# A routed-expert stage in float32: who splits the next stage's weights

## The chip, the cores and the metric

One of the eight cores of a Trainium2 chip runs the whole kernel. The metric is device time in microseconds (us). A core has these engines: TensorE (PE; its weight loads are listed as PEld), VectorE (DVE), ScalarE (ACT), GpSimd (POOL) and SyncE (SP), which here only issues transfers. GpSimd issues the indirect transfers (gathers and scatters).

## The reference

A feed-forward layer with routed experts, an attention layer, and the same feed-forward layer again, each on a layer-normalised input and added to x. There are 4096 tokens of width 512 in float32.

```python
x = x + 0.5 * _L0_ffn_ref(_layernorm(x), gate_w, bias, w_gate, w_up, w_down, sg, su, sd)
x = x + _L0_attn_ref(_layernorm(x), wq, wk, wv, wo, gq, gk)
x = x + 0.5 * _L0_ffn_ref(_layernorm(x), gate_w, bias, w_gate, w_up, w_down, sg, su, sd)
```

In the feed-forward layer a router picks 6 of 32 experts for each token, and an expert takes at most 192 tokens:

```python
g = jnp.einsum('ech,eih->eci', xb, w_gate)
u = jnp.einsum('ech,eih->eci', xb, w_up)
inter = jax.nn.silu(g) * u
yb = jnp.einsum('eci,ehi->ech', inter, w_down)
```

A shared expert runs on all tokens beside them. Attention projects with `wq`, `wk`, `wv` (together 512x768) and `wo` (512x512).

## The kernel before, in words

**Split numbers.** To reach float32 accuracy in matmuls of the type fp32r, every operand is kept as two parts: `hi`, a rounded copy, and `lo = x - hi`. ScalarE makes the copies, VectorE subtracts. Weights are split the same way after they are loaded.

**Stages.** `build_program` runs `ffn(0, ...)`, `attention(...)`, `ffn(1, ...)`. An `ffn` is `front` (norm, router, shared expert, lists of slots) and then `routed_experts`, which the change touches. It is called with n = 0 and n = 1.

**An expert step.** The 32 experts are worked in steps; expert e has buffers u = e % 2, and i = e // 2. All engines work from their own program and meet at semaphores:

- SP loads the weights of expert e + 2 (1.5 MB) into `raw[u]` when the last third of expert e has been split (`lo_ready`).
- GpSimd gathers the 192 token rows of an expert into `xg[u]` (two indirect transfers of 96 rows, `gather_next`) and adds its output rows into `acc` in memory (two indirect transfers, `scatter`). A scatter waits for the output (`y_ready`) and until the scatter before it has landed (`added`); then it also frees an output buffer for ScalarE (`y_free`).
- TensorE transposes the gathered rows, computes gate and up of one expert, then the down product of the one before.
- ScalarE, in `step(i, u)`: copies the transposed tokens (`turn`), splits a third of the next expert's weights (`split(..., 0)`), unloads the gate, splits the second third, silu, unloads up, makes the `hi` of the inner product, scales the output of the previous expert (`weigh`), splits the last third.
- VectorE follows with the subtractions (`turn`, `split`, `split_inner`), the sums of partial gate and up results, and silu times up. At the end of `turn` it copies the indices of a later gather and signals `col_done`, on which `gather_next` waits.

**Attention weights.** During the first expert stage (n = 0) the attention weights are loaded and split too, in ten chunks of 128x512 float32 (six of `w_qkv`, four of `w_out`), through the six staging buffers `xs`. SP loads the first six at the stage's start and the other four later, when a buffer has been split (`att_split`). ScalarE makes `hi` (L1002) and VectorE `lo` (L1083), in `split_chunk`, one chunk after each of ten steps. For that the first ten of these steps are written out in the programs of ScalarE and VectorE; the rest run in a hardware loop (`Fori`). With n = 1 there are no chunks, and all of them run in the loop.

Lines that matter: L947 copy of a third of the weights, L1032 its subtraction, L1039 the subtraction for the transposed tokens (it reads PSUM), L1049 and L1053 the sums of gate and up (they read PSUM), L1058 silu times up, L1063 the inner `lo`, L965 silu, L899 gather, L910 scatter. Two lines of `front` are GpSimd's: L353 clips the shared expert's inner values (one tensor input), L356 subtracts for their `lo`. L564 to L599 there are VectorE's routing arithmetic. L1519 is GpSimd's normalisation in attention.

Of the kernel before, what the change touches and what calls it, by code (L numbers as in the profile page):

```python
# [7 lines left out]
F32 = mybir.dt.float32  # L8
# [4 lines left out]
ALU = mybir.AluOpType  # L13
ACT = mybir.ActivationFunctionType
# [7 lines left out]
E, TOPK, FF = 32, 6, 256  # L22
# [9 lines left out]
XS = 6  # L32
# [63 lines left out]
def own_semaphore(nc, k, name):  # L96

    k.ffn_semaphores.append(nc.alloc_semaphore(name=name))
    return k.ffn_semaphores[-1]
# [720 lines left out]
def routed_experts(nc, a, k, n, htab, acc, slots, raw, xs, w_loaded, y_stored):  # L820

    with ExitStack() as ctx:
        sb = lambda name, shape, dt: ctx.enter_context(nc.sbuf_tensor(f"{name}{n}", shape, dt))
        pb = lambda name: ctx.enter_context(nc.psum_tensor(f"{name}{n}", [P, 512], F32))
        sem = lambda name: own_semaphore(nc, k, f"{name}{n}")
# [29 lines left out]
        d_ready, y_ready = sem("e_d_ready"), sem("e_y_ready")  # L855
        part = lambda t, c, m: t[:, 2 * c:2 * c + 2, m, :]
        if n == 0:
            att_loaded, att_hi, att_split = ([sem(f"e_att_loaded{u}_") for u in range(XS)], sem("e_att_hi"),
                                              sem("e_att_split"))
            cut = lambda ap, c: ap.rearrange("p k c -> p (k c)")[:, c * D:(c + 1) * D]  # L860
            attention_chunks = [tuple(cut(ap, c) for ap in (hi[:, :, :], lo[:, :, :], from_))
                                for hi, lo, from_, size in ((k.wqkv_hi, k.wqkv_lo, a["w_qkv"], WQKV),
                                                            (k.wo_hi, k.wo_lo, a["w_out"], H * D))
                                for c in range(size // D)]
# [4 lines left out]
        with nc.Block() as block:  # L869

            @block.sync
            def _(sp):
                if n == 0:
                    for c, (hi, lo, from_) in enumerate(attention_chunks):
                        if c < XS:
                            sp.wait_ge(y_stored[c], 16 * ((NT - 1 - c) // XS + 1))
                            sp.dma_start(xs[c][:, :], from_).then_inc(att_loaded[c], 16)
                for i in range(E // 4):
                    for u in range(2):
                        e = 2 * i + u  # L880
                        sp.wait_ge(lo_ready, 3 * e + 3)
                        sp.dma_start(raw[u][:, :], a["w_experts"][e + 2, :, :]).then_inc(w_loaded[u], 16)
                        if n == 0 and XS <= e - 1 + XS - 1 < len(attention_chunks):
                            c = e - 1 + XS - 1
                            sp.wait_ge(att_split, c - XS + 1)
                            sp.dma_start(xs[c % XS][:, :], attention_chunks[c][2]).then_inc(att_loaded[c % XS], 16)
                with sp.Fori(E // 4, E // 2 - 1) as i:
                    for u in range(2):
                        e = 2 * i + u
                        sp.wait_ge(lo_ready, 3 * e + 3)  # L890
                        sp.dma_start(raw[u][:, :], a["w_experts"][bass.ds(e + 2, 1), :, :].rearrange("o p c -> p (o c)")).then_inc(w_loaded[u], 16)

            @block.gpsimd
            def _(pool):
                pool.sem_inc(y_free, 2)

                def gather(u):
                    for q in range(2):
                        pool.indirect_dma_start(xg[u][q][:, :], None, htab,  # L899
                                                bass.IndirectOffsetOnAxis(ap=gather_idx[u][:, q:q + 1], axis=0)).then_inc(gathered[u], 16)  # L900

                def scatter(i, u, first=False):
                    e = 2 * i + u
                    pool.wait_ge(y_ready, 2 * e + 2 + 2)
                    if not first:
                        pool.wait_ge(added, 32 * e)
                        pool.sem_inc(y_free, 1)
                    pool.sem_inc(seen, 1)  # L908
                    for q in range(2):
                        pool.indirect_dma_start(acc, bass.IndirectOffsetOnAxis(ap=add_idx[u][:, q:q + 1], axis=0),  # L910
                                                y[u][q][:, :], None, compute_op=ALU.add).then_inc(added, 16)

                def gather_next(i, u):
                    pool.wait_ge(col_done, 2 * i + u + 1)
                    pool.sem_inc(seen, 1)
                    gather(u)

                for u in range(2):
                    pool.tensor_copy(gather_idx[u][:, :], slots[:, 2 * u:2 * u + 2])
                pool.drain()  # L920
                gather(0)
                gather(1)
                gather_next(0, 0)
                gather_next(0, 1)
                for u in range(XS):
                    pool.wait_ge(y_stored[u], 16 * ((NT - 1 - u) // XS + 1))
                gather_next(1, 0)
                scatter(0, 0, first=True)
                gather_next(1, 1)
                scatter(0, 1)  # L930
                with pool.Fori(2, E // 2 - 1) as i:
                    for u in range(2):
                        gather_next(i, u)
                        scatter(i - 1, u)
                for i in (E // 2 - 2, E // 2 - 1):
                    for u in range(2):
                        scatter(i, u)
                pool.wait_ge(added, 32 * E)

            @block.scalar  # L940
            def _(act):
# [7 lines left out]
                def turn(i, u):  # L949
                    e = 2 * i + u  # L950
                    for c in range(2):
                        act.wait_ge(t_ready, 2 * e + c + 1)
                        act.activation(part(xt[u], c, 0), turned(c), ACT.Copy).then_inc(t_hi, 1)
# [28 lines left out]
                def step(i, u, ahead=True, behind=True):  # L982
                    ni, nu = (i, 1) if u == 0 else (i + 1, 0)
                    pi = i if u == 1 else i - 1
                    if ahead:
                        turn(ni, nu)
                        split(ni, nu, 0)
                    unload_gate(i, u)
                    if ahead:
                        split(ni, nu, 1)  # L990
                    gate(i, u)
                    unload_up(i, u)
                    split_inner(i, u)
                    if behind:
                        weigh(pi, nu)
                    if ahead:
                        split(ni, nu, 2)

                def split_chunk(c):
                    hi, lo, from_ = attention_chunks[c]  # L1000
                    act.wait_ge(att_loaded[c % XS], 16 * (c // XS) + 16)
                    act.activation(hi, xs[c % XS][:, :], ACT.Copy).then_inc(att_hi, 1)  # L1002

                split(0, 0, 0)
                split(0, 0, 1)
                turn(0, 0)
                split(0, 0, 2)
                step(0, 0, behind=False)
                pairs = len(attention_chunks) // 2 if n == 0 else 0
                for i in range(pairs):  # L1010
                    step(i, 1)
                    split_chunk(2 * i)
                    step(i + 1, 0)
                    split_chunk(2 * i + 1)
                with act.Fori(pairs, E // 2 - 1) as i:
                    step(i, 1)
                    step(i + 1, 0)
                step(E // 2 - 1, 1, ahead=False)
# [3 lines left out]
            def _(dve):  # L1022
# [43 lines left out]
                def step(i, u, ahead=True):  # L1066
                    ni, nu = (i, 1) if u == 0 else (i + 1, 0)
                    if ahead:
                        turn(ni, nu)
                        split(ni, nu, 0)  # L1070
                    add_gate(i, u)
                    if ahead:
                        split(ni, nu, 1)
                    add_up(i, u)
                    gate(i, u)
                    split_inner(i, u)
                    if ahead:
                        split(ni, nu, 2)

                def split_chunk(c):  # L1080
                    hi, lo, from_ = attention_chunks[c]
                    dve.wait_ge(att_hi, c + 1)
                    dve.tensor_tensor(lo, xs[c % XS][:, :], hi.bitcast(F32), ALU.subtract).then_inc(att_split, 1)  # L1083

                split(0, 0, 0)
                split(0, 0, 1)
                turn(0, 0)
                split(0, 0, 2)
                step(0, 0)
                pairs = len(attention_chunks) // 2 if n == 0 else 0  # L1090
                for i in range(pairs):
                    step(i, 1)
                    split_chunk(2 * i)
                    step(i + 1, 0)
                    split_chunk(2 * i + 1)
                with dve.Fori(pairs, E // 2 - 1) as i:
                    step(i, 1)
                    step(i + 1, 0)
                step(E // 2 - 1, 1, ahead=False)
# [669 lines left out]
```

## Time and profile before

| | |
|---|---|
| median of 3 runs | 1691.99 us (1688.28 to 1696.8) |
| the profiled execution | 1691.99 us |
| its span | 1690.2 us |
| mean granted clock of TensorE | 0.962 |
| first expert stage | about 218 to 540 us |
| attention | about 550 to 1170 us |
| second expert stage | about 1370 to 1690 us |

The profile shows one execution. A span is the time between the first and the last instruction. "Busy" counts instructions at work; an idle time is given with what ended it. Where two engines compete for something inside the chip, the wait is part of an instruction's duration.

### The profile page before, as it was taken

Reading aid. Unit: us, or ns where it says so; the run is one execution under the profiler, and the core shown is the slowest. Engines: PE = TensorE matmul, PEld = TensorE weight load, DVE = VectorE, ACT = ScalarE, POOL = GpSimd, SP = SyncE. Lnnn points to the kernel's source line nnn. Section 1 sums busy time; section 2 is a strip of 40 time slices with the busy share of each in tenths; the row PEclk is TensorE's granted clock in tenths of the full one; section 3 lists DMA queues with packets and bytes.
Section 4 is the critical chain, followed back from the end, with each engine's and each line's share of the span. In section 5 each row is a group of like instructions: output and inputs, shape, how many; then the busy total and the mean of one; then the engine's idle time right before and its main releaser. Section 6 shows DMA issues by size and latency. Waiting matters only on the chain. (4 is left out here: it accounts for less than half of the span.)

```text
span 1690.2 us, 26016 instructions
## 1 busy us (share of the span) xinstructions
PE 1483.3 (88%) x8434; PEld 1232.9 (73%) x8436; DVE 1112.2 (66%) x2284; ACT 1028.2 (61%) x2108; POOL 767.1 (45%) x659
## 2 busy tenths in 40 slices
PE   5999969899994589999999999995999869999994
PEld 4877758777773477887887887774887758778773
DVE  4659857777773256666666675664649857777773
ACT  5762447777773266666667666753762537777773
POOL 0123235555653475666556556420113225556563
PEclk9999979999998789999999999997999989999998
DMA  7736358889994111111111110115655448999994
GB/s 268 239 128 205 107 187 267 253 256 259 266 253 79 64 39 51 38 38 63 38 44 45 63 38 32 32 38 179 212 175 158 139 152 255 269 255 266 268 258 72
DMA packets 94599, 255.57 MB, mean 151 GB/s; under 512 B 19153, under 2 KB 20113, under 8 KB 86193
## 3 DMA queue, kind: packets, MB, share of 16 engines
q1 hardware_dynamic: 71984, 202.58, 35.8%
q0 software_dynamic: 22528, 51.92, 14.4%
q8 instruction: 45, 0.74, 0.2%
q14 instruction: 42, 0.34, 0.1%
HBM read 185.70 MB, written 68.76 MB: 151 GB/s over the span
## 5 line engine op out<-in xcount | busy, mean ns | idle before, releaser
L1032 DVE TENSOR_TENSOR e_w_lo<-e_raw,e_w_hi 128x1024 fp32r<-128x1024 f32 x192 | 233.6, 1218 | 108.7 <-ACT e_w_hi L947 100.5
L947 ACT ACTIVATE e_w_hi<-e_raw 128x1024 fp32r<-128x1024 f32 x192 | 202.6, 1056 | 29.2 <-PEq L270 20.8
L1548 POOL TENSOR_SCALAR t_prob<-t_prob,t_inv 128x128 f32<-128x128 f32 (+7 forms) x128 | 112.0, 875 | 221.7 <-DVE t_inv L1455 221.7
L1122 PE MATMUL e_ps_gate<-e_xt,e_w_hi 128*128 128x384 f32 x512 | 161.3, 378 | 38.6 <-DVE e_w_lo L1032 38.5
L899 POOL DMA_INDIRECT e_xg<-htab,e_gather_idx x128 | 140.0, 1093 | 63.5 <-issue 39.3
L910 POOL DMA_INDIRECT x_after_ffn<-e_y,e_add_idx x64 | 104.4, 1631 | 114.8 <-DMA x_after_ffn<-e_y,e_add_idx 92.1
L910 POOL DMA_INDIRECT out<-e_y,e_add_idx x64 | 104.7, 1637 | 104.3 <-DMA out<-e_y,e_add_idx 83.8
L1122 PE MATMUL e_ps_up<-e_xt,e_w_hi 128*128 128x384 f32 x512 | 151.8, 361 | 0.0
L353 POOL TENSOR_SCALAR d_inter<-d_inter 128x512 f32<-128x512 f32 x32 | 26.5, 827 | 267.8 <-DVE d_inter L518 267.6
L1350 ACT ACTIVATE t_prob<-a_wide,t_neg_max,a_q_scale 128x128 f32<-128x128 f32 (+7 forms) x128 | 106.5, 832 | 54.0 <-DVE t_neg_max L1449 53.8
L1122 PEld LDWEIGHTS e_ps_gate<-e_xt,e_w_hi 128*128 128x128 f32 x512 | 99.0, 193 | 48.6 <-issue 28.9
L1123 PE MATMUL e_ps_gate<-e_xt,e_w_lo 128*128 128x192 f32 x512 | 131.3, 256 | 0.0
L1123 PE MATMUL e_ps_up<-e_xt,e_w_lo 128*128 128x192 f32 x512 | 129.4, 253 | 0.0
L1357 ACT ACTIVATE t_pt<-a_bank 128x512 fp32r<-128x512 f32 x144 | 84.1, 597 | 67.7 <-PE a_bank L1625 67.5
L1460 DVE TENSOR_TENSOR t_pt<-a_bank,t_pt 128x512 fp32r<-128x512 f32 x144 | 96.1, 683 | 43.1 <-ACT t_pt L1357 42.6
L87 PE MATMUL e_ps_down<-e_w_hi,e_in_hi 128*96 128x512 f32 x256 | 101.1, 395 | 2.9 <-ACT e_y L979 2.9
L89 PE MATMUL e_ps_down<-e_w_hi,e_in_lo 128*96 128x512 f32 x256 | 101.5, 396 | 0.0
L1123 PEld LDWEIGHTS e_ps_gate<-e_xt,e_w_lo 128*128 128x128 f32 x512 | 100.4, 196 | 0.0
L88 PE MATMUL e_ps_down<-e_w_lo,e_in_hi 128*96 128x512 f32 x256 | 100.2, 392 | 0.0
L1123 PEld LDWEIGHTS e_ps_up<-e_xt,e_w_lo 128*128 128x128 f32 x512 | 98.0, 191 | 0.0
L1447 DVE TENSOR_REDUCE t_top<-a_wide 128x1 f32<-128x128 f32 (+7 forms) x128 | 95.5, 746 | 1.8 <-PE a_wide L1617 1.6
L1122 PEld LDWEIGHTS e_ps_up<-e_xt,e_w_hi 128*128 128x128 f32 x512 | 96.4, 188 | 0.0
(222 smaller groups left out, 4476.9 us busy)
## 6 DMA issues: line engine op xcount, KB each, us to landing
e_raw<-in_w_experts SPq DMA_DIRECT2D x64, 1536.0 KB
htab<-d_h SPq DMA_DIRECT2D x16, 1024.0 KB, 5.3
d_x<-in_x SPq DMA_DIRECT2D x16, 512.0 KB, 6.8
d_xs<-in_x SPq DMA_DIRECT2D x32, 256.0 KB, 3.5
x_after_ffn<-d_xs SPq DMA_DIRECT2D x32, 256.0 KB, 3.2
q_x<-x_after_ffn SPq DMA_DIRECT2D x32, 256.0 KB, 3.1
t_res<-x_after_ffn SPq DMA_DIRECT2D x32, 256.0 KB, 2.6
x_after_attention<-t_res SPq DMA_DIRECT2D x32, 256.0 KB, 2.0
```

The costliest lines, as they stand in the source:

```text
L87: pe.matmul(out, wh, mh, start=first, stop=False)
L88: pe.matmul(out, wh, ml, start=False, stop=False)
L89: return pe.matmul(out, wl, mh, start=False, stop=last)
L899: pool.indirect_dma_start(xg[u][q][:, :], None, htab, bass.IndirectOffsetOnAxis(ap=gather_idx[u][:, q:q + 1], axis=0)).then_inc(gathered[u ...
L910: pool.indirect_dma_start(acc, bass.IndirectOffsetOnAxis(ap=add_idx[u][:, q:q + 1], axis=0), y[u][q][:, :], None, compute_op=ALU.add).then ...
L947: act.activation(w_hi[u][:, cols], raw[u][:, cols], ACT.Copy).then_inc(hi_ready, 1)
L1032: dve.tensor_tensor(w_lo[u][:, cols], raw[u][:, cols], w_hi[u][:, cols].bitcast(F32), ALU.subtract).then_inc(lo_ready, 1)
L1122: pe.matmul(out, w[0][:, c, cols], xt[u][:, c, :, :], start=c == 0, stop=False)
L1123: got = pe.matmul(out[:, 0:CAP], w[1][:, c, cols], xt[u][:, c, 0, :], start=False, stop=c == KB - 1)
L1350: act.activation(prob[:, u, 0:width(i)], ps_s[i % 2][:, 0:width(i)], ACT.Exp, scale=q_scale[:, i // H % QSLOTS, i % H:i % H + 1], bias=neg ...
L1460: dve.tensor_tensor(pt[1][g % 3][:, :], bank("prob", T, c)[:, :], pt[0][g % 3][:, :].bitcast(F32), ALU.subtract).then_inc(p_lo, 1)
L1548: pool.tensor_scalar(prob[:, u, 0:width(i)], prob[:, u, 0:width(i)], inv[:, u:u + 1], 1.0, ALU.mult, ALU.mult).then_inc(p_ready, 1)
```

## The change

The ten chunks are split on GpSimd in place of ScalarE and VectorE: copy, a drain, then the subtraction, all in `split_chunk` of GpSimd's program. They stand in steps e = 4 to 13, between a gather and a scatter. GpSimd's steps of this stretch are written out, and those of ScalarE and VectorE go back into the loop. SP asks for the last four chunks at e = 5 to 8 where it was e = 2 to 5. The semaphore `att_hi` goes. With n = 1 the program does what it did.

```diff
-                        if n == 0 and XS <= e - 1 + XS - 1 < len(attention_chunks):
-                            c = e - 1 + XS - 1
+                        if n == 0 and XS <= e - 4 + XS - 1 < len(attention_chunks):
+                            c = e - 4 + XS - 1
                             sp.wait_ge(att_split, c - XS + 1)
                             sp.dma_start(xs[c % XS][:, :], attention_chunks[c][2]).then_inc(att_loaded[c % XS], 16)
...
+                def split_chunk(c):
+                    hi, lo, from_ = attention_chunks[c]
+                    pool.wait_ge(att_loaded[c % XS], 16 * (c // XS) + 16)
+                    pool.tensor_copy(hi, xs[c % XS][:, :])
+                    pool.drain()
+                    pool.tensor_tensor(lo, xs[c % XS][:, :], hi.bitcast(F32), ALU.subtract).then_inc(att_split, 1)
...
-                with pool.Fori(2, E // 2 - 1) as i:
+                chunks = len(attention_chunks) if n == 0 else 0
+                for e in range(4, 4 + chunks):
+                    gather_next(e // 2, e % 2)
+                    split_chunk(e - 4)
+                    scatter(e // 2 - 1, e % 2)
+                with pool.Fori((4 + chunks) // 2, E // 2 - 1) as i:
                     for u in range(2):
                         gather_next(i, u)
                         scatter(i - 1, u)
...
-                def split_chunk(c):
-                    hi, lo, from_ = attention_chunks[c]
-                    act.wait_ge(att_loaded[c % XS], 16 * (c // XS) + 16)
-                    act.activation(hi, xs[c % XS][:, :], ACT.Copy).then_inc(att_hi, 1)
-
...
-                pairs = len(attention_chunks) // 2 if n == 0 else 0
-                for i in range(pairs):
-                    step(i, 1)
-                    split_chunk(2 * i)
-                    step(i + 1, 0)
-                    split_chunk(2 * i + 1)
-                with act.Fori(pairs, E // 2 - 1) as i:
+                with act.Fori(0, E // 2 - 1) as i:
                     step(i, 1)
                     step(i + 1, 0)
...
-                def split_chunk(c):
-                    hi, lo, from_ = attention_chunks[c]
-                    dve.wait_ge(att_hi, c + 1)
-                    dve.tensor_tensor(lo, xs[c % XS][:, :], hi.bitcast(F32), ALU.subtract).then_inc(att_split, 1)
-
...
-                with dve.Fori(pairs, E // 2 - 1) as i:
+                with dve.Fori(0, E // 2 - 1) as i:
```

## Rows read from the trace of the kernel before

**Rows 1.** The page: busy time by engine, and DMA tenths in 40 slices.
```profile
PE 1483.3 (88%) x8434; PEld 1232.9 (73%) x8436; DVE 1112.2 (66%) x2284; ACT 1028.2 (61%) x2108; POOL 767.1 (45%) x659
...
DMA  7736358889994111111111110115655448999994
```

**Rows 2.** ScalarE's timeline, both expert stages (start, duration, what).
```profile
247.46 0.51 ACT L965 ACTIVATE e_silu<-e_gate_sum 128x384 f32<-128x384 f32 x1
...
343.72 0.52 ACT L965 ACTIVATE e_silu<-e_gate_sum 128x384 f32<-128x384 f32 x1 [1.07 <-DVE e_gate_sum L1049]
...
1512.30 0.52 ACT L965 ACTIVATE e_silu<-e_gate_sum 128x384 f32<-128x384 f32 x1 [0.99 <-DVE e_gate_sum L1049]
...
1521.27 0.53 ACT L965 ACTIVATE e_silu<-e_gate_sum 128x384 f32<-128x384 f32 x1 [0.85 <-DVE e_gate_sum L1049]
```

**Rows 3.** VectorE's timeline of one step with a chunk.
```profile
300.83 1.23 DVE L1032 TENSOR_TENSOR e_w_lo<-e_raw,e_w_hi 128x1024 fp32r<-128x1024 f32 x1 [1.63 <-ACT e_w_hi L947]
301.97 0.69 DVE L1083 TENSOR_TENSOR wqkv_lo<-d_xs,wqkv_hi 128x512 fp32r<-128x512 f32 x1
302.57 1.01 DVE L1039 TENSOR_TENSOR e_xt<-e_ps_t,e_xt 128x384 fp32r<-128x384 f32 x2
...
303.69 1.22 DVE L1032 TENSOR_TENSOR e_w_lo<-e_raw,e_w_hi 128x1024 fp32r<-128x1024 f32 x1
...
305.30 1.21 DVE L1032 TENSOR_TENSOR e_w_lo<-e_raw,e_w_hi 128x1024 fp32r<-128x1024 f32 x1
...
308.21 0.56 DVE L1063 TENSOR_TENSOR e_in_lo<-e_inter,e_in_hi 128x384 fp32r<-128x384 f32 x1 [0.59 <-ACT e_in_hi L970]
310.40 1.23 DVE L1032 TENSOR_TENSOR e_w_lo<-e_raw,e_w_hi 128x1024 fp32r<-128x1024 f32 x1 [1.63 <-ACT e_w_hi L947]
```

**Rows 4.** GpSimd's timeline of the same step.
```profile
302.44 1.55 POOL L910 DMA_INDIRECT x_after_ffn<-e_y,e_add_idx  x1 [3.25 <-DMA x_after_ffn<-e_y,e_add_idx]
304.30 1.93 POOL L910 DMA_INDIRECT x_after_ffn<-e_y,e_add_idx  x1 [0.31 <-issue]
306.53 0.96 POOL L899 DMA_INDIRECT e_xg<-htab,e_gather_idx  x1 [0.30 <-issue]
307.80 0.97 POOL L899 DMA_INDIRECT e_xg<-htab,e_gather_idx  x1 [0.30 <-issue]
311.93 1.64 POOL L910 DMA_INDIRECT x_after_ffn<-e_y,e_add_idx  x1 [3.16 <-DMA x_after_ffn<-e_y,e_add_idx]
```

**Rows 5.** GpSimd's lines L353, L356, L1519: duration in ns, min/median/max.
```profile
L353 POOL TENSOR_SCALAR d_inter<-d_inter x32: 612/617/1706, 36.1 to 1358.1; 128x512 f32<-128x512 f32 x32
...
L356 POOL TENSOR_TENSOR d_in_lo<-d_inter,d_in_hi x32: 1262/1293/3150, 37.4 to 1359.4; 128x512 fp32r<-128x512 f32 x32
...
L1519 POOL TENSOR_SCALAR q_h<-q_x,q_mv,q_rstd x32: 2060/2076/2088, 559.2 to 1038.8; 128x512 f32<-128x512 f32 x32
```

**Rows 6.** Timelines of GpSimd and VectorE in the front stage, two encounters.
```profile
116.14 1.29 POOL L356 TENSOR_TENSOR d_in_lo<-d_inter,d_in_hi 128x512 fp32r<-128x512 f32 x1 [2.49 <-ACT d_in_hi L418]
...
116.17 2.34 DVE L566 SCALAR_TENSOR_TENSOR r_t<-r_t,r_t 128x1024 f32<-128x1024 f32 x1
...
123.17 1.52 POOL L353 TENSOR_SCALAR d_inter<-d_inter 128x512 f32<-128x512 f32 x1 [5.73 <-DVE d_inter L518]
...
123.00 1.22 DVE L576 TENSOR_TENSOR r_t<-r_score,r_bias 128x1024 f32<-128x1024 f32 x1
```

**Rows 7.** Timelines of GpSimd and VectorE in one step of the second expert stage.
```profile
1525.77 0.96 POOL L899 DMA_INDIRECT e_xg<-htab,e_gather_idx  x1 [0.30 <-issue]
...
1526.27 1.22 DVE L1032 TENSOR_TENSOR e_w_lo<-e_raw,e_w_hi 128x1024 fp32r<-128x1024 f32 x1 [1.63 <-ACT e_w_hi L947]
...
1528.53 1.22 DVE L1032 TENSOR_TENSOR e_w_lo<-e_raw,e_w_hi 128x1024 fp32r<-128x1024 f32 x1
```

**Rows 8.** Waits of 350 to 505 us: engine, for whom, total us, times, longest.
```profile
ACT e_w_hi L947 <- DMA e_raw<-in_w_experts: 4.2, 4, 1.1
PE e_ps_t L1111 <- DMA e_xg<-htab,e_gather_idx: 4.1, 4, 1.1
```

More of the change, by code:

```diff
@@ L857, in routed_experts @@
         if n == 0:
-            att_loaded, att_hi, att_split = ([sem(f"e_att_loaded{u}_") for u in range(XS)], sem("e_att_hi"),
-                                              sem("e_att_split"))
+            att_loaded, att_split = [sem(f"e_att_loaded{u}_") for u in range(XS)], sem("e_att_split")
             cut = lambda ap, c: ap.rearrange("p k c -> p (k c)")[:, c * D:(c + 1) * D]
@@ L1089, in _ @@
                 step(0, 0)
[L1090 to L1095, printed above, removed]
-                with dve.Fori(pairs, E // 2 - 1) as i:
+                with dve.Fori(0, E // 2 - 1) as i:
                     step(i, 1)
```

## The prediction

> **What bounds the kernel now.** I read the page first: TensorE is busy 88% of the span, VectorE 66%, ScalarE 61%, GpSimd 45%, and the row of tenths for DMA shows two stages near full (slices 7 to 12 and 34 to 39) [rows 1]. Those are the two expert stages, and the change touches only the first. Shares don't say what one expert costs, so I took the timeline of each engine there. ScalarE's silu (L965) runs once an expert. It starts at 247.46 us and, ten experts on, at 343.72; in the middle of the second expert stage, which has no attention chunks, two follow each other by 8.97 us [rows 2]. VectorE's timeline gives a chunk step from its own last third of a weight split (L1032 at 300.83) to the next (310.40): 9.57 us [rows 3]. So a step with a chunk costs 0.60 us more than a step without.
>
> Why 0.60: the chunk's subtraction (L1083) starts 1.14 us after L1032, and L1039 0.60 us after that [rows 3]. From there VectorE runs without a gap to 307.6. Before the next L1032 it idles 1.63 us for ScalarE's copy L947, and ScalarE in turn idled for VectorE's results: one loop passes through both. Time put into VectorE between these L1032s lengthens the step one for one. ScalarE's own 0.62 us of the chunk lies beside VectorE's and is no second cost. GpSimd in the same step issues two scatters and two gathers, 302.44 to 308.77, and then waits 3.16 us for the scatters to land [rows 4]. That wait is where the change puts its work.
>
> **The change, part by part.**
>
> *Removed from ScalarE and VectorE:* ten copies and ten subtractions. Ten chunks by 0.60 us [rows 2, 3] is -6.0 us. The first of the ten steps was longer for another reason (start of the stage); that stays.
>
> *Removed: unrolling on these two engines, added: unrolling on GpSimd.* The loop form of steps exists in the trace already, in the 8.97 us pair [rows 2]; no branch shows in it. I price it at nothing; what hides GpSimd's is its 3.16 us wait.
>
> *Added to GpSimd, per chunk:* a one-input copy of 128x512 and a two-input subtraction of 128x512 with fp32r output. The subtraction is the very form of L356: median 1.29 us, up to 3.15 where it was contended. The copy is not in the trace at this size; nearest is L353, one input, 128x512, constant operands: 0.61 us at least, 0.62 in the median. From above, L1519, 128x512 with two per-partition operands, takes 2.07 us [rows 5]. I take 0.61, since a copy has no per-partition operand. A gap of 0.30 us stands ahead of each GpSimd DMA [rows 4]; I take it ahead of the copy too, and half of it (0 to 0.30 as bounds) for the drain. Sum: 0.30 + 0.61 + 0.15 + 1.29 = 2.35 us, and 0.30 more to the scatter. 2.65 is under the 3.16 us wait: on GpSimd itself it is hidden. Its whole step becomes 6.33 + 2.65 = 8.98 us, against a step of about 9.6.
>
> *What isn't hidden: VectorE is held up.* The front stage shows it both ways [rows 6]. GpSimd's L356 starts at 116.14; VectorE's L566 with two SBUF inputs starts at 116.17 and lasts 2.34 us, that is, 1.26 us until L356 is through and then about its 1.1 to 1.2 of work. At 123.00 VectorE's L576 came first, and GpSimd's L353 took 1.52 in place of 0.61, ending 0.5 after L576. So the one that starts second waits for the whole of the first. VectorE's L1032, L1058 and L1063 all have two SBUF inputs; L1039, L1049 and L1053 read PSUM.
>
> Now the place. Call S the natural start of L1032's last third. GpSimd's second gather ends at 308.77, S is 310.40: -1.63 [rows 3, 4]. Copy -1.33 to -0.72, drain, subtraction -0.57 to +0.72. VectorE wants S and gets S + 0.72. With the bounds of the drain this is 0.57 to 0.87. The delay reaches the step in full, by the loop above. In the next round the phase returns: the scatter waits behind VectorE's next L1032 as it does now, the second gather again ends some 1.6 ahead of S.
>
> There is a second phase, as in the second stage: the gather ends at 1526.73, S is 1526.27, so +0.46 [rows 7]. The copy is then held by L1032 to +1.22 and ends at +1.83, the subtraction runs from +1.98 to +3.27, and the next L1032, due at +2.26 (1528.53), is 1.01 late. Steps in which the scatter comes late fall into this phase. Nothing excludes either, so I take the middle, 0.86 us a chunk: +8.6 us.
>
> The Trainium skill, "SBUF — State Buffer", section "SBUF: two separate sides", speaks against the change by the same mechanism: the port pair of VectorE and GpSimd is locked for a whole instruction. The two encounters agree [rows 6]. The skill's "GPSIMD Engine Reference", section 3.1, puts two-input work at about 2.5 cycles an element as a floor, an estimate of 1.07 us for 512 elements at 1.2 GHz. By it each delay would be 0.22 us less, and the sum 2.2 us lower; the 1.29 of [rows 5] decides.
>
> *Moved: four chunk loads on SP's queue,* from beside expert loads e = 2 to 5 to e = 5 to 8. Each now waits for a GpSimd chunk: chunk 0 is done near 273 us, and SP asks for it at e = 5, about 283, so SP does not stall and the expert load behind it isn't late. Needed by GpSimd more than 30 us later. Cost nothing; if the cover went, SP would hold back the next 1.5 MB expert load.
>
> **Sum:** 1691.99 - 6.0 + 8.6 = 1694.6 us. The profiled execution's 1691.99 is also the median of the three runs.
>
> **Rivals.**
>
> *Hidden altogether.* If GpSimd's work fell into VectorE's free stretches (1.6 us before S, 1.0 us after it), or the two did not exclude each other, steps would be 8.97. For it: 2.65 fits in 3.16. Against: the encounters [rows 6], and 1.29 us doesn't fit in 1.04. But at 8.97 the DMA begins to bind: in the loop without chunks ScalarE waited four times for weights and TensorE four times for gathers, about 1 us each [rows 8]. One such stretch of about 0.6 more comes with ten faster steps. 1691.99 - 6.0 + 0.6 = 1686.6.
>
> *GpSimd becomes the bound (slower).* If the copy costs L1519's 2.07 us, GpSimd's step is 6.33 + 2.65 + 1.46 = 10.44, and the scatters, so the gathers, so TensorE's transposes slip with it. Ten steps of 10.44 for ten of 9.57 give +8.7: 1700.7 us. It decides from the point where GpSimd's sum passes the step of about 9.7, 0.7 us above my figure; one wait of 1.22 behind an L1032 could do that also. Against: L353's 0.61.
>
> *Late weights.* VectorE's later L1032 also frees the raw weights later, so the next load is issued 0.7 later. With steps of 9.7 there is slack over the 9.0 or so at which such waits appear [rows 8]; if it bites, four stretches of 1.1: 1699.
>
> **How the numbers follow.** Forecast 0.55, with its own range 1690 to 1698; hidden, or largely, 0.2; GpSimd bound 0.15; late weights or other 0.1. The runs of before spread over 0.5%, about what can be told from no change, so I count 8.5 us as the border. Faster by more needs over 8.5 and only 6.0 is there to take: 0.06, for what I have not seen. Slower by more: most of GpSimd bound and a little of the rest, 0.14. Within: 0.80. The range runs from the hidden case to the GpSimd-bound one, 1686 to 1701.
>
> **What the profile would show.** Right: no chunk work on ScalarE and VectorE; ten GpSimd copies of 0.6 (more when held) and ten subtractions of 1.3; VectorE's L1032 from about 270 to 365 us with many of 1.9 to 2.3 us in place of 1.22; silu to silu 9.6 to 10.0 in these steps; the wait ahead of the scatter down from 3.2 to under 1. From e = 14 on, and in attention and the second stage, all as before. Wrong: L1032 unchanged at 1.22 and steps of 8.97 (hidden), or copies of 2 us and scatters with no wait ahead of them for ten steps with y waiting (GpSimd bound). A gather phase that differs from both would move the size of the delay, between 0 and 1.3 us a chunk.

## The result, and the profile after

The changed kernel takes 1747.04 us in the median of four runs (1742.22 to 1751.76), the kernel before 1693.78 in the same comparison: a ratio of 1.0337, 95% interval 1.0295 to 1.0379. It is slower by 53 us. I had forecast 1694.6 and a range up to 1701. The profiled execution took 1754.33 us, more than any of the four; its span is 1752.5.

The page of the changed kernel, the lines that answer to [rows 1], with the granted clock between them:

```profile
PE 1508.2 (86%) x8434; PEld 1255.1 (72%) x8436; DVE 1113.4 (64%) x2274; ACT 1027.8 (59%) x2098; POOL 788.7 (45%) x679
...
PEclk9999979888999779999999999998999989999998
DMA  7745467656898410111111111103664447999994
```

GpSimd is busy for 22 us more and VectorE for no less, though ten subtractions left it; nothing there is 50 us. The loss shows in the tenths: in slices 7 to 10 the DMA engines fall from 8 and 9 to between 5 and 7, and in slices 8 to 10 the granted clock is 8 tenths where TensorE has less to do (before, 9 in all three: `PEclk9999979999998789999999999997999989999998`). SP starts attention's first load (`a_cos`) at 604.14 us, where before it was 549.53. So 54.6 of the 62.3 us by which the span grew arise before attention; the other 7.7 were not followed up, and the medians are only 53 us apart. GpSimd's scatters of experts 1 and 12 start 155.2 us apart, before 105.0: these eleven steps, ten of them with a chunk, hold 50 us of it.

GpSimd's timeline of one such step (start, duration, what, idle time before). It answers to [rows 4]:

```profile
297.83 1.47 POOL L898 DMA_INDIRECT e_xg<-htab,e_gather_idx  x1 [0.30 <-issue]
299.61 1.29 POOL L898 DMA_INDIRECT e_xg<-htab,e_gather_idx  x1 [0.30 <-issue]
300.89 0.88 POOL L915 CAST wqkv_hi<-d_xs 128x512 fp32r<-128x512 f32 x1
307.38 1.26 POOL L917 TENSOR_TENSOR wqkv_lo<-d_xs,wqkv_hi 128x512 fp32r<-128x512 f32 x1 [5.61 <-issue]
308.81 1.48 POOL L909 DMA_INDIRECT x_after_ffn<-e_y,e_add_idx  x1 [0.16 <-issue]
310.59 1.98 POOL L909 DMA_INDIRECT x_after_ffn<-e_y,e_add_idx  x1 [0.31 <-issue]
312.88 1.47 POOL L898 DMA_INDIRECT e_xg<-htab,e_gather_idx  x1 [0.30 <-issue]
```

From gather to gather it is 15.05 us, and the rows fill it: nothing is left over but 5.61 us between copy and subtraction. There stands only the drain. The four issues take 6.22 us together, where [rows 4] has 5.41. The copy (0.88) and the subtraction (1.26) are near what I had priced (0.61 and 1.29). The wait for the scatter to land, 3.16 in [rows 4], is gone. TensorE's and ScalarE's timelines of the same step say what the drain ends with, and who pays:

```profile
307.22 1.54 PE L1100 MATMUL e_ps_t<-ident,e_xg 96*128 96x96 f32 x8 [4.90 <-DMA e_xg<-htab,e_gather_idx]
```
```profile
307.53 0.20 ACT L987 ACTIVATE e_add_idx<-slots 96x2 uint32 x1 [5.67 <-POOLq L906]
```

TensorE starts to transpose at 307.22, released by the landing of the gathers; 0.16 us later GpSimd's subtraction starts. ScalarE waited 5.67 us for the output buffer (`y_free`), which GpSimd's program frees after it has issued the subtraction. The same pair of starts recurs, 292.25 and 292.42, 321.81 and 321.98: in nine of the ten steps TensorE waits for the gathers, and the subtraction starts 0.16 or 0.17 us after it does. (In the first, TensorE had not come to wait.) For all ten chunks:

```profile
L917 POOL TENSOR_TENSOR wqkv_lo<-d_xs,wqkv_hi x6: 1265/1270/1282, 276.8 to 351.4; 128x512 fp32r<-128x512 f32 x6
L917 POOL TENSOR_TENSOR wo_lo<-d_xs,wo_hi x4: 1265/1269/1282, 365.3 to 407.0; 128x512 fp32r<-128x512 f32 x4
its engine sat idle before it (us, times) until:
  issue: 49.3, 10
```

49.3 us in ten waits, 4.93 each, from 3.79 to 6.67. Two stretches of the window table (length, busy us of PE, PEld, DVE, ACT, POOL, then granted clock, DMA share, GB/s):

```profile
320.00:360.00 40.00, 28.45 (x147) 25.99 (x148) 18.90 (x33) 20.17 (x35) 24.16 (x18) 0.79 0.58 159
...
460.00:500.00 40.00, 39.10 (x251) 34.41 (x251) 29.28 (x52) 28.91 (x52) 22.64 (x17) 1.00 0.82 232
```

The first lies among the steps with a chunk. There the kernel before has a clock of 1.00 and a DMA share of 0.86.

### The profile page after: what moved, and what is told of

It is laid out like the page before. It is cut to its first block and busy times, and to the rows that moved or that the text cites. A ratio compares the mean times of both kernels' runs of the same rounds, so it can differ in the third digit from the quotient of the medians.

```text
span 1752.5 us, 26196 instructions
## 1 busy us (share of the span) xinstructions
PE 1508.2 (86%) x8434; PEld 1255.1 (72%) x8436; DVE 1113.4 (64%) x2274; ACT 1027.8 (59%) x2098; POOL 788.7 (45%) x679
## 5 line engine op out<-in xcount | busy, mean ns | idle before, releaser
L1111 PE MATMUL e_ps_gate<-e_xt,e_w_hi 128*128 128x384 f32 x512 | 177.9, 407 | 20.3 <-DVE e_w_lo L1032 20.1
L898 POOL DMA_INDIRECT e_xg<-htab,e_gather_idx x128 | 146.5, 1145 | 65.0 <-issue 39.0
L353 POOL TENSOR_SCALAR d_inter<-d_inter 128x512 f32<-128x512 f32 x32 | 26.2, 818 | 268.8 <-DVE d_inter L518 268.7
L1100 PE MATMUL e_ps_t<-ident,e_xg 96*128 96x96 f32 x512 | 63.2, 274 | 91.3 <-DMA e_xg<-htab,e_gather_idx 90.7
L1112 PE MATMUL e_ps_gate<-e_xt,e_w_lo 128*128 128x192 f32 x512 | 138.6, 271 | 0.0
L1100 PEld LDWEIGHTS e_ps_t<-ident,e_xg 96*128 96x128 f32 x512 | 53.9, 157 | 111.1 <-issue 84.4
L1111 PEld LDWEIGHTS e_ps_gate<-e_xt,e_w_hi 128*128 128x128 f32 x512 | 108.9, 213 | 27.3 <-issue 15.2
L1112 PEld LDWEIGHTS e_ps_gate<-e_xt,e_w_lo 128*128 128x128 f32 x512 | 110.2, 215 | 0.0
L1112 PEld LDWEIGHTS e_ps_up<-e_xt,e_w_lo 128*128 128x128 f32 x512 | 98.7, 193 | 0.0
```

The costliest lines, as they stand in the source:

```text
L898: pool.indirect_dma_start(xg[u][q][:, :], None, htab, bass.IndirectOffsetOnAxis(ap=gather_idx[u][:, q:q + 1], axis=0)).then_inc(gathered[u ...
L1100: got = pe.transpose(ps_t[c][:, at:at + HALF], xg[u][q][:, (2 * c + b) * P:(2 * c + b + 1) * P], k.ident[0:HALF, 0:HALF])
L1111: pe.matmul(out, w[0][:, c, cols], xt[u][:, c, :, :], start=c == 0, stop=False)
L1112: got = pe.matmul(out[:, 0:CAP], w[1][:, c, cols], xt[u][:, c, 0, :], start=False, stop=c == KB - 1)
```

## The experiments

The theory after the result ("drain"): GpSimd's drain ends only when the indirect transfers in flight have landed, and scatter, output buffer and next gather queue behind it. The rival ("contention"): elementwise work on GpSimd, and the port that it shares with VectorE (the mutual waits of [rows 6]), lengthen the steps. All times are medians; "before" is the kernel before on the same chip in the same comparison.

| kernel | us | before | ratio, 95% interval |
|---|---|---|---|
| semaphore in place of the drain | 1696.59 | 1694.74 | 1.0014, 0.9997 to 1.0031 |
| before, drain between gather and scatter | 1757.69 | 1694.74 | 1.0385, 1.0329 to 1.0441 |
| before, drain behind the scatter | 1710.89 | 1694.74 | 1.0101, 1.0065 to 1.0137 |
| copy on ScalarE, subtraction on GpSimd | 1695.34 | 1694.74 | 1.0014, 0.9998 to 1.0030 |
| before, explicit wait for the gathers | 1744.57 | 1695.74 | three of four runs 1743.87 to 1754.0, one 1699.91 |
| subtraction when VectorE is through | 1691.17 | 1695.74 | 0.9971, 0.9961 to 0.9982 |
| the same in halves, twenty steps | 1691.59 | 1695.74 | 0.9977, 0.9960 to 0.9994 |
| before, drains in five steps only | 1763.84 | 1695.74 | three of four runs 1763.0 to 1768.38, one 1694.96 |
| before, one drain | 1695.91 | 1693.82 | 1.0015, 1.0001 to 1.0029 |
| before, explicit wait for the scatter | 1710.42 | 1693.82 | 1.0092, 1.0071 to 1.0112 |

**A semaphore in place of the drain.**

```diff
-                    pool.tensor_copy(hi, xs[c % XS][:, :])
-                    pool.drain()
+                    pool.tensor_copy(hi, xs[c % XS][:, :]).then_inc(att_hi, 1)
+                    pool.wait_ge(att_hi, c + 1)
```

> The changed kernel with a semaphore in place of GpSimd's drain: the copy signals, the subtraction waits for that. Theory 'drain' (in the changed kernel the drain ends only when the two gathers issued just ahead of it have landed, and everything on GpSimd queues behind that): the waits of 4 to 6.7 us between copy and subtraction go, steps come back to 9.0 to 10.0 us, and the time is 1688 to 1700 us. Rival 'contention' (GpSimd's elementwise work and the shared port are what lengthen the steps): steps stay near 14 us and the time over 1735. My own forecast of before, 1694.6, is the sum for this kernel if the theory 'drain' is the whole story.

1696.59 us, a ratio of 1.0014. The whole loss hangs on this one instruction; "contention" as the cause of the 53 us falls. What is left of the change is near what I had summed, though the ratio's interval also holds 1. GpSimd's and VectorE's timelines in one step of this kernel:

```profile
309.78 0.96 POOL L899 DMA_INDIRECT e_xg<-htab,e_gather_idx  x1 [0.30 <-issue]
310.75 1.53 POOL L916 CAST wqkv_hi<-d_xs 128x512 fp32r<-128x512 f32 x1
312.36 1.29 POOL L918 TENSOR_TENSOR wqkv_lo<-d_xs,wqkv_hi 128x512 fp32r<-128x512 f32 x1
```
```profile
310.27 1.54 DVE L1033 TENSOR_TENSOR e_w_lo<-e_raw,e_w_hi 128x1024 fp32r<-128x1024 f32 x1 [1.63 <-ACT e_w_hi L959]
...
312.78 0.89 DVE L1046 COPY e_gather_idx<-slots 96x2 uint32 x1
313.59 1.21 DVE L1033 TENSOR_TENSOR e_w_lo<-e_raw,e_w_hi 128x1024 fp32r<-128x1024 f32 x1
```

This is the second phase of the prediction: the gather ends 0.47 us after S, the copy is held to 1.53, and the next L1033 comes at S + 3.32 where 2.26 is its place [rows 7], 1.06 late. The delay lies elsewhere than I had said: 0.31 us of it in the L1033 at S, which took 1.54 though it was listed ahead of the copy, and 0.74 in VectorE's small copy of the indices (L1046), which took 0.89 and ended with GpSimd's subtraction, where a step of the first phase shows it with 0.15. Subtraction follows copy by the semaphore within 0.08 us. From silu to silu, the first three steps are of the other phase (9.42, 9.63, 9.43 us), the next seven take 10.03 to 10.06. Together 98.7 us against 89.7 at 8.97: 9.0 us of delay, where I had 8.6.

**A bare drain in the kernel before.** Chunks stay on ScalarE and VectorE; GpSimd's ten steps are written out:

```diff
+                for e in range(4, 4 + chunks):
+                    gather_next(e // 2, e % 2)
+                    pool.drain()
+                    scatter(e // 2 - 1, e % 2)
```

> The kernel before, chunks left on ScalarE and VectorE, with nothing but a drain added on GpSimd between gather and scatter in the ten steps e = 4 to 13 (written out, as in the changed kernel). Theory 'drain': the scatter now waits for the gathers to land, steps of 12.5 to 14 us, 1725 to 1745 us in all. Rival 'contention': a drain with no elementwise work ahead of it costs under 0.3 us, all of it in the wait for the scatter: 1690 to 1695 us.

1757.69 us, more than the changed kernel itself. So the drain needs no elementwise work beside it. I had expected 1745 at most, and the course was other than I had thought. At first the drain costs nothing: it takes the place of the wait for the scatter, and steps stay at 9.6 us from silu to silu. From about 330 us on the scatters start 12 to 15 us apart, and 11.5 to 12 us apart to the end of the stage, long after the last drain. GpSimd, ScalarE and TensorE there:

```profile
463.47 1.47 POOL L910 DMA_INDIRECT x_after_ffn<-e_y,e_add_idx  x1 [4.12 <-DMA x_after_ffn<-e_y,e_add_idx]
465.24 2.47 POOL L910 DMA_INDIRECT x_after_ffn<-e_y,e_add_idx  x1 [0.30 <-issue]
468.02 1.46 POOL L899 DMA_INDIRECT e_xg<-htab,e_gather_idx  x1 [0.30 <-issue]
469.78 0.96 POOL L899 DMA_INDIRECT e_xg<-htab,e_gather_idx  x1 [0.30 <-issue]
475.00 1.47 POOL L910 DMA_INDIRECT x_after_ffn<-e_y,e_add_idx  x1 [4.26 <-DMA x_after_ffn<-e_y,e_add_idx]
```
```profile
462.74 0.20 ACT L981 ACTIVATE e_add_idx<-slots 96x2 uint32 x1 [2.54 <-POOLq L907]
```
```profile
463.88 1.54 PE L1116 MATMUL e_ps_t<-ident,e_xg 96*128 96x96 f32 x8 [3.58 <-DMA e_xg<-htab,e_gather_idx]
```

No drain is left in these rows. Each scatter waits for the one before to land, ScalarE waits for the scatter to free its buffer, and TensorE for the gather that stands behind the scatter. I read this as a ring in which the landings are exposed. In the kernel before GpSimd waits for landings too, 31.0 us in ten waits from 290 to 380 us, but in that stretch neither ScalarE waits for a buffer nor TensorE for a gather: the ring turns beside the steps.

**The drain behind the scatter, and explicit waits.** Three kernels, each the kernel before with one of these three lines in the ten steps:

```diff
                     gather_next(e // 2, e % 2)
+                    pool.wait_ge(gathered[e % 2], 32 * (e // 2 + 2))   # explicit wait for the gathers
                     scatter(e // 2 - 1, e % 2)
+                    pool.drain()                                       # drain behind the scatter
+                    pool.wait_ge(added, 32 * (e - 1))                  # explicit wait for the scatter
```

> As the kernel before this in the list, but the drain stands behind the scatter and ahead of the next gather. If the drain waits for every indirect transfer in flight, the gathers are issued only when the scatter has landed (some 5 to 6 us after its issue): steps of 12 us or more, 1715 to 1745 us. If it waits for gathers only (transfers that write this engine's memory side), those have mostly landed by then: within 5 us of before. Rival 'contention': as before, 1690 to 1695.

> The kernel before with no drain, but with an explicit wait of GpSimd between gather and scatter (e = 4 to 13) until the gathers just issued have landed. If a drain of GpSimd is nothing else than such a wait, this kernel does what the one with a drain in that place did: 1745 to 1770 us, with the same two spells (steps of 9.6 first, then 11 to 13.5 us to the end of the stage). Rival: the drain waits for more than the landing (all of GpSimd's queue and rings, the earlier scatter too), or costs something of its own; then this one is at least 15 us faster, 1695 to 1740.

> The kernel before with an explicit wait of GpSimd, behind the scatter and ahead of the next gather (e = 4 to 13), until the scatter just issued has landed, and no drain. If a drain waits for scatters too, and for nothing else of weight, this one repeats the run with the drain in that place: 1705 to 1716 us. If the drain there did less, or something of its own, it differs by over 8 us.

The drain behind the scatter gives 1710.89 us and the explicit wait in its place 1710.42: the same. The drain ahead of the scatter gives 1757.69 and the wait for the gathers 1744.57, with one run at 1699.91; its profiled execution repeats both spells, 9.6 us from silu to silu and then scatters 15.1 us and later 11.5 to 13.3 apart. The run at 1699.91 never fell into the second, it seems, but it has no trace. The median lies between the two ranges that I had set (from 1745, or to 1740). Even without that run the explicit wait stands at 1743.87 to 1754.0 against the drain's 1749.27 to 1767.32, so for the gathers these runs don't show that the two cost the same. Behind the scatter the next gather waits 4.18 us with the drain and 4.40 with the wait, in one step of each:

```profile
299.18 1.44 POOL L910 DMA_INDIRECT x_after_ffn<-e_y,e_add_idx  x1 [0.30 <-issue]
304.81 0.96 POOL L899 DMA_INDIRECT e_xg<-htab,e_gather_idx  x1 [4.18 <-issue]
...
307.34 1.78 POOL L910 DMA_INDIRECT x_after_ffn<-e_y,e_add_idx  x1 [0.30 <-issue]
```
```profile
285.57 0.96 POOL L899 DMA_INDIRECT e_xg<-htab,e_gather_idx  x1 [4.40 <-DMA x_after_ffn<-e_y,e_add_idx]
```

(First the drain, then the wait.) With the drain, the scatter after that gather starts at once (0.30), so the earlier scatter had landed. GpSimd's drain waits for scatters as for gathers, and behind the scatter it is, within what these runs resolve, nothing more than that wait. I had expected 1715 at least behind the scatter. It costs less there, I take it, since by the order of the programs a gather has about two steps until TensorE asks for it; no run tests this.

**Fewer drains.**

> The kernel before with the bare drain between gather and scatter in only five steps (e = 4 to 8). In the run with ten drains the first six left the steps at 9.6 us, and the slow steps of 11 to 13.5 us then lasted to the end of the stage, ten steps after the last drain. If slow steps begin only after enough drains have pushed the scatters back, this one stays at 1693 to 1698 us. If a single late scatter is enough to bring the slow steps, which then hold themselves up, it is at 1720 us or more.

> The kernel before with a single bare drain on GpSimd, between gather and scatter at e = 6. A drain itself is worth at most one landing, some 6 us. If the slow steps of 11 to 13.5 us hold themselves up once a scatter has come too late, part or all of the runs are at 1740 to 1780 us, in two heaps. If they need the drains to repeat, all are at 1693 to 1702.

```diff
-                    pool.drain()
+                    if e < 4 + 5:      # the other kernel: if e == 6
+                        pool.drain()
```

One drain: 1692.89 to 1700.19 us, no run far off. Five: 1763 to 1768 in three runs and 1694.96 in one. So one late scatter is made up again, and several can tip the stage into the slow ring, which then holds itself. How many it takes is not shown: from silu to silu the slow steps begin at 283 us with five drains, at the second of them, and at 336 with ten, at the seventh. In both traces, and in that of the explicit wait, a scatter that waits 7.9 to 8.4 us for its output (`e_y`) stands at the start of the slow spell. In the profiled execution with five, scatters are still 11.5 to 12 us apart twenty steps after the last drain. Why the changed kernel leaves the ring at about 430 us (its steps go 13.9, 12.2, 10.6, 9.5) and these don't is open.

**Copy on ScalarE, subtraction on GpSimd.**

Against the changed kernel, in GpSimd's `split_chunk`; ScalarE gets its own `split_chunk` back, as before:

```diff
-                    pool.wait_ge(att_loaded[c % XS], 16 * (c // XS) + 16)
-                    pool.tensor_copy(hi, xs[c % XS][:, :])
-                    pool.drain()
+                    pool.wait_ge(att_hi, c + 1)
                     pool.tensor_tensor(lo, xs[c % XS][:, :], hi.bitcast(F32), ALU.subtract).then_inc(att_split, 1)
```

> The copy of each chunk stays on ScalarE, only the subtraction goes to GpSimd, between gather and scatter; no drain is needed, since the copy comes from another engine. Theory 'drain': 1686 to 1698 us; VectorE's steps lose their 0.60 and are held up by at most one GpSimd subtraction of 1.27 (VectorE's L1032 shows single runs of up to 2.5 us). Rival 'contention': one of the two GpSimd instructions remains, so about half of the loss, over 1715 us.

1695.34 us, against "contention" again. Its steps alternate: 8.97 where the subtraction falls ahead of S, 10.64 (once 10.11) where it falls behind it. VectorE and GpSimd in a step of the second kind:

```profile
298.73 2.89 DVE L1042 TENSOR_TENSOR e_w_lo<-e_raw,e_w_hi 128x1024 fp32r<-128x1024 f32 x1 [1.63 <-ACT e_w_hi L957]
```
```profile
299.23 1.30 POOL L916 TENSOR_TENSOR wqkv_lo<-d_xs,wqkv_hi 128x512 fp32r<-128x512 f32 x1
```

VectorE is listed first and still ends 1.1 us after GpSimd: 1.67 us longer than its 1.22. By the listed starts that is not the order of [rows 6].

**Placing the subtraction.** If the port sets what is left, waiting for VectorE should pay. Against the kernel just shown:

```diff
                     gather_next(e // 2, e % 2)
+                    pool.wait_ge(lo_ready, 3 * e + 3)
                     split_chunk(e - 4)
```

> Copy on ScalarE, subtraction on GpSimd, and GpSimd waits with it until VectorE's last third of the split is through (lo_ready), so that it starts in the 1.04 us in which VectorE reads PSUM. Theory 'port': 1.29 us in a gap of 1.04, so VectorE's next L1032 is late by 0.25 to 0.4 in every one of the ten steps (9.2 to 9.4 us each, against 9.57 before and 8.97 or 10.64 with the subtraction unplaced): 1689 to 1693 us, a ratio of 0.997 to 1.000. Rival: the later scatter costs more than the port gives back, 1695 or more, with steps over 9.6.

> As the kernel before this, but each subtraction is cut into two halves of 256 columns, one in each of twenty steps (e = 4 to 23), each started when VectorE's last third is through. Theory 'port': half a subtraction, about 0.65 us, fits the 1.04 us gap, so VectorE is not held up at all and the steps take 8.97 us, with a stretch of about 0.6 to 1 us now and then where weights or gathers are late: 1686 to 1690 us, a ratio of 0.995 to 0.998. Rival: waiting on VectorE in twenty steps makes scatters and gathers late, 1692 or more.

In the second kernel SP also asks for the last four chunks later, at e = 8, 10, 12 and 14. Both kernels are a little faster than the kernel before: the ratios are 0.9971 (0.9961 to 0.9982) and 0.9977 (0.9960 to 0.9994), 0.3 and 0.2%. VectorE, then GpSimd, in the first:

```profile
271.12 1.23 DVE L1043 TENSOR_TENSOR e_w_lo<-e_raw,e_w_hi 128x1024 fp32r<-128x1024 f32 x1 [1.63 <-ACT e_w_hi L958]
273.67 1.21 DVE L1043 TENSOR_TENSOR e_w_lo<-e_raw,e_w_hi 128x1024 fp32r<-128x1024 f32 x1
```
```profile
272.44 1.29 POOL L916 TENSOR_TENSOR wqkv_lo<-d_xs,wqkv_hi 128x512 fp32r<-128x512 f32 x1 [2.97 <-DMA x_after_ffn<-e_y,e_add_idx]
```

The subtraction starts 0.09 us after VectorE's L1043 has ended, so it is that wait which ended last, and not the landing that the row names. VectorE's second L1043 is 2.55 us behind the first, 0.29 late, and seven of the ten steps take 9.25 to 9.26. The other three take 10.06, 10.79 and 9.72; TensorE waited 5.78 us for a gather there. The profiled execution is this kernel's slowest, 1698.32 us. In halves (0.74 us each) it is 2.26 us behind, not late at all, and most steps take 8.97. But then data is late now and then (9.79, 9.5, 11.1 us): ScalarE waited 1.25 us for weights and TensorE up to 5.4 for a gather. The halves' 1691.59 is above the 1690 I had expected at most.

## Why the prediction was wrong

**The step that failed** is the term for the drain: "half of it (0 to 0.30 as bounds) for the drain". It measured 4.93 us a chunk in the mean. I took the bound from a gap between GpSimd instructions that has nothing to do with a drain, and asked nowhere what is in flight when it is issued: two gathers, whose issue had ended 0.9 and 2.5 us before the copy did in the step shown, and the trace of before shows that a scatter lands only 5.7 us after its issue has ended [rows 4]. With 4.9 for 0.15, GpSimd's step is 8.98 + 4.8 = 13.8 us, and ten of them in place of 9.57 are 42 us; measured are scatters 14.1 us apart and 50 us in eleven steps. Part of what is missing are GpSimd's own issues, 0.8 us longer in the step shown than in [rows 4]; why is open.

**What followed from it.** "On GpSimd itself it is hidden" fell. The rival "GpSimd becomes the bound" came true as a mechanism: scatters, gathers and TensorE's transposes slipped with it. I had named the point from which it decides, a sum past 9.7 us, and looked for the missing 0.7 in the copy. The upper end of the range, 1701, was that rival with the copy at 2.07 us; the drain stood in it with 0.15. With 0.30 as the drain's highest bound, nothing in the working could reach 1747.

**What held.** The cost of a chunk before, 0.60 us: with the chunk's work out of VectorE's way most steps take 8.97 (the kernel in halves). The subtraction at 1.27 against 1.29, and the copy from 0.62, though up to 0.96, against 0.61; SP, which did not stall. The gaps of 0.30 that I had put ahead of the copy and ahead of the scatter measured 0 and 0.16. With the drain out of the way VectorE's delays summed to 9.0 us against 8.6, in the two phases worked out: 0.45 to 0.66 in the first, lower than the 0.72 (0.57 to 0.87) that I had, and 1.06 in the second (1.01). Three steps were of the first phase and seven of the second, where I had taken the middle: that the sums agree so well is partly luck. The L1033s took 1.5 to 1.9 us, not 1.9 to 2.3. The ratio of that kernel, 1.0014 (0.9997 to 1.0031), is close to that of my sum, 1694.6 to 1691.99, 1.0015, but no change at all would fit it too. That says the rest of the working was near enough, not that the forecast was: the changed kernel has the drain.

**Where a part held less well.** That the instruction which starts second waits for the whole of the first is not a rule: L1042 was listed first and waited. Nor did the section of the Trainium skill's "SBUF — State Buffer" on its two separate sides hold there as far as it gives the pair to whichever starts first: by the listed starts of this trace, 298.73 and 299.23 us, it went to the second, and the measurement decides. The 2.5 cycles an element that the prediction takes from the Trainium skill's "GPSIMD Engine Reference" stand in its section 2.1, "Instruction dispatch". The estimate of 1.07 us worked out from it stays under the 1.27 measured. And "hidden altogether" would have needed the subtraction ahead of S, which happened in every second step of the kernel with the copy on ScalarE.

## What to carry to other kernels

Before you price an instruction that waits, list what is outstanding on that engine when it is issued: here a drain behind two gathers cost 4.9 us a chunk, and the same dependency through a semaphore 0.08. An engine with transfers in flight is a poor place for an instruction that waits for all of them. Where two engines hold each other up, place the guest's work by a semaphore of the host: the same subtraction cost every second step 1.67 us unplaced, a step 0.29 placed, and nothing in halves. In time that was worth 0.3% at most.

## What the runs showed of the hardware

GpSimd's drain behind indirect transfers ends with their landing: in nine of ten steps the next instruction started 0.16 or 0.17 us after TensorE had started on the gathered rows, and behind scatters a drain took the time of an explicit wait for them (1710.89 and 1710.42 us). A two-input subtraction of GpSimd that was listed 0.50 us after a two-input one of VectorE lengthened the latter by 1.67 us, and was not lengthened itself. TensorE's granted clock was 0.79 over 320 to 360 us of the changed kernel, where it idled 3.6 to 5.5 us in a step for gathers, and 1.00 over 460 to 500 with steps of 9 us; eight transposes took 1.54 us in two of the three steps there and 0.82 at 277 us, which is about the distance of its levels of 1.2 and 2.4 GHz.
